# A reordered chunk schedule in a Mamba-and-FFN block, with the scan's carry copies on GpSimd

### What is the reference?

```python
h = layernorm(x) * (1 + ca) + sa
xs, res = split(h @ W_in.T)                       # 256 + 256
xc = silu(causal_conv4(xs) + conv_b)
dt, B, C = split(xc @ W_x.T)                      # 64, 16, 16
delta = softplus(dt @ W_dt.T + b_dt)
# scan over tokens, for each of 256 channels and 16 states:
h_t = exp(delta * A) * h_(t-1) + (delta * xc) * B
y_t = sum over states of h_t * C
x = x + ga * ((y * silu(res)) @ W_out.T)
h = layernorm(x) * (1 + cb) + sb
x = x + gb * sum over e of ((silu(h @ Wg[e]) * (h @ Wu[e])) @ Wd[e])
```

### Which lines change?

It does three things. The copy of a unit's last scan columns to `carry` goes from ScalarE, just ahead of the exponentials that fill the slot again, to GpSimd, just behind the product with C; ScalarE and VectorE wait for it with semaphores. In `boundary` the normalization of chunk i+2, `apply(0, i + 2)`, goes from the end to behind the first exponentials. And the tasks of TensorE and ScalarE between the blocks of the feed-forward network sit at other blocks; on VectorE `post_mean` goes one step ahead, before a scan.

```diff
--- before.py
+++ after.py
@@ -401,20 +401,19 @@
 
                 pre = i < NC - 1
                 tasks = {}
+                if i > 1:
+                    tasks[0, 1] = lambda: ffn_tail(i - 2)
                 if pre:
-                    tasks[0, -1] = lambda: pre_turn(i + 1, misc_pre(i, 0))
-                if i > 1:
-                    tasks[0, 0] = lambda: ffn_tail(i - 2)
-                if pre:
-                    tasks[0, 1] = lambda: in_proj(i + 1, misc_pre(i, 1), 0)
+                    tasks[0, 0] = lambda: pre_turn(i + 1, misc_pre(i, 0))
+                    tasks[0, 2] = lambda: in_proj(i + 1, misc_pre(i, 1), 0)
                     tasks[0, 7] = lambda: in_proj(i + 1, misc_pre(i, 2), 1)
-                    tasks[1, 0] = lambda: x_proj(i + 1, misc_pre(i, 3))
-                    tasks[1, 3] = lambda: dt_proj(i + 1, misc_pre(i, 4), 0)
-                    tasks[1, 5] = lambda: dt_proj(i + 1, misc_pre(i, 5), 1)
-                tasks[1, 7] = lambda: in_proj(i, misc_post(i, 0), 2)
-                tasks[2, 1] = lambda: in_proj(i, misc_post(i, 1), 3)
+                    tasks[1, 2] = lambda: x_proj(i + 1, misc_pre(i, 3))
+                    tasks[1, 4] = lambda: dt_proj(i + 1, misc_pre(i, 4), 0)
+                    tasks[1, 6] = lambda: dt_proj(i + 1, misc_pre(i, 5), 1)
+                tasks[1, 12] = lambda: in_proj(i, misc_post(i, 0), 2)
+                tasks[2, 12] = lambda: in_proj(i, misc_post(i, 1), 3)
                 tasks[3, 7] = lambda: out_proj(i, misc_post(i, 2))
-                tasks[3, 14] = lambda: post_turn(i, misc_post(i, 3))
+                tasks[3, 13] = lambda: post_turn(i, misc_post(i, 3))
                 for part in range(PARTS):
                     for k in range(-1, 2 * BLOCKS):
                         if k >= 0:
@@ -560,20 +559,12 @@
                         act.wait_ge(lo_done, u + 1)
                     else:
                         act.wait_ge(hc_made, UNITS * c + u - SLOTS + 1)
-                        was = UNITS * c + u - SLOTS
-                        keep_carry(was // UNITS, was % UNITS)
+                        act.wait_ge(carry_kept, min(UNITS * c + u - SLOTS + 1, UNITS * (NC - 1)))
                     for m in range(2):
                         n = 2 * j + m
                         last = nc.scalar.activation(ring[:, u % SLOTS, m, :], delta[:, hf, :], ACT.Exp,
                                                     scale=a_neg[:, hf, n:n + 1])
                     last.then_inc(exp_done, 1)
-
-            def keep_carry(c, u):
-
-                j, hf = u // HALVES, u % HALVES
-                nc.scalar.activation(carry[:, c % CB + 1, hf, 2 * j:2 * j + 2], ring[:, u % SLOTS, :, L - 1],
-                                     ACT.Copy).then_inc(carry_kept, 1)
-                act.wait_ge(carry_kept, UNITS * c + u + 1)
 
             def silu_gate(c, k, hf):
                 act.wait_ge(misc_filled, k + 1)
@@ -642,17 +633,17 @@
 
                 if i < NC - 1:
                     exps(i + 1, 4, 4)
-                post_rstd(i)
+                if i < NC - 2:
+                    apply(0, i + 2)
                 if i < NC - 1:
                     exps(i + 1, 5, 5)
+                post_rstd(i)
                 apply(1, i)
                 if i < NC - 1:
                     exps(i + 1, 6, 6)
                 post_h(i, misc_post(i, 3))
                 if i < NC - 1:
                     exps(i + 1, 7, 7)
-                if i < NC - 2:
-                    apply(0, i + 2)
 
             boundary(0)
 
@@ -675,19 +666,19 @@
                     nc.scalar.preload_act_table(ACT.Silu)
                     behind = {}
                     if part == 0 and pre:
-                        behind[-1] = lambda: pre_h(i + 1, misc_pre(i, 0))
-                        behind[1] = lambda: take_xs(i + 1, misc_pre(i, 1), 0)
+                        behind[0] = lambda: pre_h(i + 1, misc_pre(i, 0))
+                        behind[2] = lambda: take_xs(i + 1, misc_pre(i, 1), 0)
                         behind[6] = lambda: silu_xc(i + 1, 0)
                         behind[7] = lambda: take_xs(i + 1, misc_pre(i, 2), 1)
                     if part == 1 and pre:
-                        behind[-1] = lambda: silu_xc(i + 1, 1)
-                        behind[2] = lambda: take_xdbl(i + 1, misc_pre(i, 3))
-                        behind[4] = lambda: take_z(i + 1, misc_pre(i, 4), 0)
-                        behind[6] = lambda: take_z(i + 1, misc_pre(i, 5), 1)
-                    if part == 1:
-                        behind[7] = lambda: silu_gate(i, misc_post(i, 0), 0)
+                        behind[0] = lambda: silu_xc(i + 1, 1)
+                        behind[3] = lambda: take_xdbl(i + 1, misc_pre(i, 3))
+                        behind[5] = lambda: take_z(i + 1, misc_pre(i, 4), 0)
+                        behind[7] = lambda: take_z(i + 1, misc_pre(i, 5), 1)
                     if part == 2:
-                        behind[2] = lambda: silu_gate(i, misc_post(i, 1), 1)
+                        behind[1] = lambda: silu_gate(i, misc_post(i, 0), 0)
+                    if part == 3:
+                        behind[1] = lambda: silu_gate(i, misc_post(i, 1), 1)
                     for k in range(-1, BLOCKS):
                         if k >= 0:
                             silu_g(i - 1, part * BLOCKS + k)
@@ -775,6 +766,8 @@
                 j, hf = u // HALVES, u % HALVES
                 if m == 0:
                     dve.wait_ge(exp_done, UNITS * c + u + 1)
+                    if not is_first(c):
+                        dve.wait_ge(carry_kept, UNITS * (c - 1) + u + 1)
                 dve.wait_ge(dbu_done, 2 * (UNITS * c + u) + m + 1)
                 n = 2 * j + m
                 h = ring[:, u % SLOTS, m, :]
@@ -948,7 +941,7 @@
                 residual(i, misc_post(i, 2))
                 post_stats(i)
                 if pre:
-                    unit(i + 1, 3, (), [lambda: post_mean(i)])
+                    unit(i + 1, 3, [lambda: post_mean(i)])
                 else:
                     post_mean(i)
                 split_h2(i)
@@ -1017,6 +1010,12 @@
                 nc.gpsimd.tensor_tensor(hc_of(c, u)[:], ring[:, u % SLOTS], c_tile[:, g % ROW_SLOTS],
                                         ALU.mult).then_inc(hc_made, 1)
 
+            def keep_carry(c, u):
+
+                j, hf = u // HALVES, u % HALVES
+                nc.gpsimd.tensor_copy(carry[:, c % CB + 1, hf, 2 * j:2 * j + 2],
+                                      ring[:, u % SLOTS, :, L - 1]).then_inc(carry_kept, 1)
+
             def add_up(c, u):
 
 
@@ -1052,6 +1051,7 @@
                                         ALU.subtract).then_inc(lo_done, 1)
             for u in range(UNITS):
                 times_c(0, u)
+                keep_carry(0, u)
                 if u == 2:
                     rstd(1)
                 if u == 11:
@@ -1063,6 +1063,8 @@
             for i in range(1, NC):
                 for u in range(UNITS):
                     times_c(i, u)
+                    if i < NC - 1:
+                        keep_carry(i, u)
                     if i < NC - 1 and u == 1:
                         rstd(i + 1)
                     add_up(i, u)
```

### What does the profiler show before the change?

The page is one execution under the profiler, slowest core; times in us unless marked ns, Lnnn a source line. Parts: engine busy times, 40 slices in busy tenths (PEclk is TensorE's granted clock), DMA queues, the critical chain, the costliest instruction groups (busy, mean ns, idle before and its releaser), DMA issues.

```text
span 942.9 us, 8843 instructions
## 1 busy us (share of the span) xinstructions
PE 761.1 (81%) x2512; PEld 464.3 (49%) x2512; DVE 765.0 (81%) x1044; ACT 573.6 (61%) x1023; POOL 666.5 (71%) x430
## 2 busy tenths in 40 slices
PE   4167538898779878898779878898779989997998
PEld 2022125455445545555445545555445555564786
DVE  5997887989687888789687888789687989985664
ACT  3544756676766756666766656666767656533554
POOL 4564665899777995699767995699767997994000
PEclk9587778899999999999989999999989999997999
DMA  8333231222041212222042213122142224200000
GB/s 332 148 112 113 82 121 52 105 91 102 26 154 70 101 68 111 67 92 101 33 146 70 101 67 112 67 93 101 34 145 71 88 67 134 67 1 1 11 1 12
DMA packets 24129, 81.80 MB, mean 87 GB/s; under 512 B 3152, under 2 KB 3472, under 8 KB 23440
## 3 DMA queue, kind: packets, MB, share of 16 engines
q1 hardware_dynamic: 24080, 81.23, 24.3%
HBM read 78.60 MB, written 2.62 MB: 86 GB/s over the span
## 4 chain that ended last, share of the span: by engine, by line
PE 30%; DVE 25%; issue 21%; ACT 20%; POOL 3%; DMA 1%; DVEq 0%; SPq 0%; ACTq 0%; POOLq 0%
ACT ring L567 7%; PE gu L352 7%; DVE ring L781 6%; DVE p_tile L788 6%; DVE dbu L771 6%; PE gu L353 6%; PE gu L354 6%; POOL p_tile L1017 3%; ACT L675 3%; PE misc L307 2%; ACT tok_z L476 2%; PE misc L314 2%; PE acc L359 1%; PE misc L322 1%; DVE gu_hi L859 1%
## 5 line engine op out<-in xcount | busy, mean ns | idle before, releaser
L1017 POOL TENSOR_TENSOR hc<-ring,c_tile 128x1024 f32<-128x1024 f32 x112 | 266.8, 2382 | 118.3 <-DVE ring L781 110.0
L781 DVE TENSOR_TENSOR_SCAN ring<-ring,carry,dbu 128x512 f32<-128x512 f32 x256 | 327.2, 1278 | 20.0 <-ACT ring L567 6.7
L586 ACT ACTIVATE p_tile<-gu 128x512 f32<-128x512 f32 x256 | 151.7, 598 | 228.2 <-PE gu L354 223.8
L352 PE MATMUL gu<-h_hi,gu_hi 128*128 128x512 f32 x512 | 238.7, 466 | 39.5 <-ACT p_tile L586 19.4
L788 DVE TENSOR_TENSOR p_tile<-gu,p_tile 128x512 f32<-128x512 f32 x256 | 173.4, 678 | 98.4 <-PE gu L354 50.8
L354 PE MATMUL gu<-h_hi,gu_lo 128*128 128x512 f32 x512 | 206.4, 403 | 0.0
L353 PE MATMUL gu<-h_lo,gu_hi 128*128 128x512 f32 x512 | 206.2, 403 | 0.0
L359 PE MATMUL acc<-p_tile,wd 128*128 128x512 f32 x448 | 199.8, 596 | 0.0
L771 DVE TENSOR_TENSOR dbu<-b_tile,du 128x512 f32<-128x512 f32 x256 | 176.2, 688 | 10.5 <-ACT du L532 3.5
L567 ACT ACTIVATE ring<-delta,a_neg 128x512 f32<-128x512 f32 x256 | 170.1, 714 | 13.5 <-issue 9.6
L352 PEld LDWEIGHTS gu<-h_hi,gu_hi 128*128 128x128 f32 x512 | 100.4, 196 | 118.0 <-DVE p_tile L788 50.5
(11 more groups left out here) (114 smaller groups left out, 712.1 us busy)
## 6 DMA issues: line engine op xcount, KB each, us to landing
b_tile<-bc_rows SPq DMA_DIRECT2D x64, 512.0 KB, 3.6
c_tile<-bc_rows SPq DMA_DIRECT2D x64, 512.0 KB, 3.7
ring<-in_w_gu SPq DMA_DIRECT2D x4, 1024.0 KB, 8.9
tok_z<-in_x SPq DMA_DIRECT2D x8, 256.0 KB, 4.1
x<-in_x SPq DMA_DIRECT2D x8, 256.0 KB, 2.7
wd<-in_w_d SPq DMA_DIRECT2D x1, 2048.0 KB, 16.2
out_tokens<-x SPq DMA_DIRECT2D x8, 256.0 KB, 2.0
bc_rows<-x_dbl SPq DMA_DIRECT2D x8, 64.0 KB, 3.4
```

The lines of the kernel that those rows point to most:

```text
L352: nc.tensor.matmul(to[:], w_hi, h2_hi[:], start=True, stop=False)
L586: nc.scalar.activation(p_tile[:, b % BLOCKS, :], gu_of(b, 0)[:], ACT.Silu).then_inc(silu_done, 1)
L781: nc.vector.tensor_tensor_scan(h, h, dbu_bank[:], carry[:, c % CB, hf, n:n + 1], ALU.mult, ALU.add).then_inc(scan_step, 1)
L1017: nc.gpsimd.tensor_tensor(hc_of(c, u)[:], ring[:, u % SLOTS], c_tile[:, g % ROW_SLOTS], ALU.mult).then_inc(hc_made, 1)
```

### What were the times without the change?

| | |
|---|---|
| median of 3 runs | 943.9 us |
| the profiled execution, its own time | 944.68 us |
| its span in the profile | 942.9 us |
| mean granted TensorE clock, share of full speed | 0.926 |
| busy: TensorE matmul (PE) | 761.1 us, 81% |
| busy: VectorE (DVE) | 765.0 us, 81% |
| busy: GpSimd (POOL) | 666.5 us, 71% |
| busy: ScalarE (ACT) | 573.6 us, 61% |
| chain that ended last | PE 30%, DVE 25%, issue 21%, ACT 20%, POOL 3% |

### Did it help?

New time over old: 0.9622, so faster.

The changed kernel takes 907.72 us (median of 4 runs, 907.61 to 908.03), against 943.27 us before: a ratio of 0.9622, 95% interval 0.9606 to 0.9639, 35.6 us less. Its profiled execution has a span of 905.9 us, 37.0 less.

The account below looks back on a forecast made before the run. Between chunks a chain across engines, not one full engine, was taken as the bound. Part 1's 18 us, about 4 from chunk 6 and 2 from chunk 0 sum to 24: 920 us, range 898 to 941.

Parts of the forecast that it names:

- GpSimd eats the boundary's gain: Boundary: first silu about 4 us sooner, nearly all eaten by ScalarE's wait for chunk i+2's statistics, in five or six boundaries.
- eight copies of 0.25 us: GpSimd ahead of chunk i+2's statistics: the new copies put them at about 452.5, while ScalarE asks at 449 or sooner.
- Part 1: x_proj two blocks later returns about 2 us of TensorE's stall, exponentials without copies 1.1; counted 3 a chunk, six chunks: 18.
- The strongest way to be slower: GpSimd copies of 0.8 us make six boundaries lose 4 to 5 us each; with colder TensorE clock 952 us; slower 0.11.
- chunk 6: Its boundary has no wait for GpSimd's statistics, so it adds about 4 us of gain.
- chunk 0: At the start of the kernel, this chunk adds about 2 us of gain.

### Why was the prediction right, and where its sum fell short?

The time was forecast at 920 us in a range of 898 to 941 and came at 907.7: the direction held, the wait that was forecast came, and the sum was 12 us short. The cause of the 35.6 us, shown by running the halves: with only the copies moved to GpSimd the kernel took 924.2 us, 19.4 less, with only the order changed 921.7, 21.9 less. To see where, a chunk is cut into stretches at ScalarE's table loads: the boundary, then exponentials and silu of each of the four parts of the feed-forward network. A chunk falls from 105.5 to 98.9 us. Without the copies ScalarE's bursts of exponentials are 1.18, 0.71 and 0.96 us shorter in parts 1, 2 and 3. By the new order part 0 is 1.66 us shorter, and by both halves the silu stretch of part 1 is 2.15 shorter, part of it through TensorE's granted clock. Part 3's silu stretch gets 0.36 us longer, and the boundary gives only 0.35.

**"GpSimd eats the boundary's gain" was right as a wait.** The forecast had ScalarE stand at the early normalization until GpSimd's statistics. It did, 2.69 us in the profile, and the boundary fell by only 0.35 us a chunk (15.75 to 15.40). Two changes to the changed kernel, made together, show that GpSimd held it there: with the statistics worked out ahead of one product with C, and with post_mean (VectorE's minus mean/std of the second norm) reading its second operand from PSUM, the wait was gone, the boundary fell to 12.36 us and the kernel to 880.1 us. The two weren't run apart; post_mean took 0.39 or 0.40 us in the changed kernel's five boundaries and 0.16 there, so the statistics are likely the larger share. The new boundary isn't worthless for all that: with the old order of the boundary and part 0 put back the kernel took 928.4 us, because part 0 gained too and because post_mean then stood 1.61 to 1.79 us.

**The reason given for that wait was wrong.** The forecast had eight copies of 0.25 us put GpSimd's statistics 2 us later. The timeline of GpSimd around one unit, before:

```profile
403.92 2.36 POOL L1017 TENSOR_TENSOR hc<-ring,c_tile 128x1024 f32<-128x1024 f32 x1 [0.17 <-POOL y L1033]
406.35 1.27 POOL L1030 TENSOR_TENSOR hc<-hc 128x512 f32<-128x512 f32 x1
```

and after:

```profile
379.04 2.36 POOL L1010 TENSOR_TENSOR hc<-ring,c_tile 128x1024 f32<-128x1024 f32 x1 [0.17 <-POOL y L1032]
381.34 0.19 POOL L1016 COPY carry<-ring 128x2 f32<-128x2 f32 x1
381.48 1.30 POOL L1029 TENSOR_TENSOR hc<-hc 128x512 f32<-128x512 f32 x1
```

From the product's start to the addition's start it is 2.43 us without the copy and 2.44 with it. The addition waits for the product's result, and the copy fits in that gap; the first step of the statistics, which doesn't need that result, came 2.33 us behind its product before (446.25 to 448.58) and 2.44 after (434.76 to 437.20). From the product of unit 10 to the finished statistics it is 46.52 us before (403.92 to 450.44) and 46.61 after (392.44 to 439.05). GpSimd lost 0.09 us to eight copies, not 2; ScalarE got there sooner, because it lost its copies in the bursts of parts 2 and 3 (0.71 and 0.96 us a chunk), and waited for a GpSimd that kept its pace. With the new order and the copies left on ScalarE the same wait was 0.99 to 1.09 us. So the forecast's delay of 2 us came near the measured one by luck: the statistics were ready 4.0 us behind the boundary's table load before and 5.3 after, for another reason than the one given.

**Part 1 came out near its forecast, partly by luck.** The forecast was 3 us a chunk, 1.1 from the exponentials and about 2 from x_proj (the product with W_x) two blocks later; measured were 1.18 in the exponentials and 2.15 in the silu stretch, 3.3. But at the same clock the new places are worth only 1.0 to 1.2 us: with the old places of part 1 and the gates put back (920.9 us) the stretch took 17.83 us at 1.00 and 19.47 at 0.91, with the new ones 16.65 to 16.87 and 18.2 to 18.3. The rest is TensorE's granted clock, which the forecast did not count. It was 0.91, 0.91, 0.83, 0.91 and 0.83 in the five stretches before and 0.91, 0.91, 1.00, 0.91 and 1.00 after. What sets it isn't shown. It isn't the wait ahead of x_proj alone: with the copies alone TensorE stood 2.83 to 2.85 us there and had 1.00 in all five, with post_mean's operand in PSUM besides it stood as long and had 0.91 in all five, and with the order alone it didn't stand and had 0.91 or 0.83.

**Two terms were missing: the bursts of parts 2 and 3, and part 0.** The sum counted part 1 alone as what stays. The copies taken out of parts 2 and 3 give 1.67 us a chunk, 1.3 net of part 3's longer silu stretch, and part 0 gives 1.66: over five chunks about 6.5 and 8.3 us, together more than the 12 us that were short; smaller terms came in below their forecast. Stretches of the kernel before (part 0, all engines), and then after:

```profile
core 0: us, PE busy (x) PEld busy (x) DVE busy (x) ACT busy (x) POOL busy (x), PEclk, DMA share, GB/s
...
462.20:480.89 18.69, 17.60 (x62) 11.73 (x61) 15.03 (x21) 10.38 (x20) 9.42 (x6) 0.91 0.38 134
```

```profile
449.42:466.44 17.02, 15.79 (x61) 10.09 (x60) 15.53 (x22) 10.27 (x20) 11.26 (x10) 1.00 0.41 147
```

The timelines of TensorE at the second group of three products in part 0's first block, before and after:

```profile
463.15 0.63 PE L352 MATMUL gu<-h_hi,gu_hi 128*128 128x512 f32 x1
463.58 0.63 PE L353 MATMUL gu<-h_lo,gu_hi 128*128 128x512 f32 x1
464.00 0.63 PE L354 MATMUL gu<-h_hi,gu_lo 128*128 128x512 f32 x1
```

```profile
449.20 0.39 PE L352 MATMUL gu<-h_hi,gu_hi 128*128 128x512 f32 x1
449.44 0.39 PE L353 MATMUL gu<-h_lo,gu_hi 128*128 128x512 f32 x1
449.66 0.40 PE L354 MATMUL gu<-h_hi,gu_lo 128*128 128x512 f32 x1
```

Before, TensorE stood 4.23 us for the normalization of chunk i+2, then the transposes and the first blocks ran at the lower level (0.43 us apart, 1.2 GHz). After, the transposes sit behind the first block and wait for nothing. TensorE's wait, 3.90 us, stands ahead of the second norm's transposes instead; the last down products behind it take the slow stretch (the boundary's granted clock is 0.89, where it was 1.00), and part 0 starts at 0.23 us apart (2.4 GHz). The h1 activation also moved behind the first silu. With the copies alone part 0 kept its 18.8 us and its clock of 0.91; with the order alone it had 17.03 us at 1.00. So this gain belongs to the order change, about 9 of the 16.5 us that the order adds on top of the copies. It isn't all clock: in the kernel with the copies alone and post_mean's operand in PSUM (913.9 us), two of the five stretches of part 0 in the old order had 1.00 and took 17.9 us, so of the 1.66 us about 0.8 is the clock and 0.9 the new places.

**The strongest way to be slower, 952 us, did not come:** it needed a GpSimd copy of 0.8 us; the copies took 0.19 us each, nearly all of it hidden.

**The smaller terms:** chunk 6, whose boundary has no such wait, gave 3.0 us (forecast 4). The start gave 0.9, where the forecast had 2 for chunk 0 and 3 for chunk 1, the first of its six chunks: chunk 1 as a whole took as long as before (121.1 and 120.9 us), for its silu stretch in part 1 grew from 20.40 to 23.51 us.

### What carries over to other kernels?

Move a small copy to an engine where it falls into a gap that the next instruction has to wait out anyway, and measure that gap from start to start, not by the busy time that the copy adds. When one engine of a chain gets faster, look at the next instruction that it waits for: here the bursts got 2.85 us a chunk shorter and the boundary 1.27 us longer for it (14.13 to 15.40), and two small edits there were worth 27.6 us. Price a wait of TensorE with the matmuls behind it: here those behind waits of 4.23 and 3.90 us ran at the lower clock.

### What did the runs show of the hardware?

post_mean, a small VectorE instruction (128x4) with two SBUF operands, stood until GpSimd's running instruction ended. It took 0.23 to 0.50 us in five boundaries before, 1.64 to 1.90 with the copies alone, and 6.28 or 6.29 us in the last chunk wherever both operands were in SBUF, and ended each time 0.01 to 0.03 us behind GpSimd's instruction; with one operand in PSUM it took 0.13 to 0.16 us in all sixteen executions of two kernels, also in the last chunk, where it ended 6.07 us ahead of GpSimd's subtraction. The profile shows the standing time as the instruction's own duration, not as idle time with a releaser, so the waits name only ScalarE waiting for VectorE. The Trainium skill, "SBUF — State Buffer", section "SBUF: two separate sides", says that VectorE and GpSimd share a pair of ports under an exclusive lock, and that a VectorE instruction with two SBUF inputs needs it against a GpSimd instruction that reads SBUF; by that rule the late ends above are the lock's, and the traces agree.

By the same rule a faster ScalarE could lengthen the boundary (15.75 to 16.84 us with the copies alone): it asked for post_mean 1.4 us earlier in GpSimd's product with C, and got it when that product ended, as before. With the operand in PSUM the boundary took 15.06 us, so 1.78 us of it were this.
